# Negated scores, a norm on ACT and other PSUM banks in the second attention of a two-layer kernel

## The chip, the cores and the metric

One core of a Trainium2 chip runs the whole kernel. The metric is the device time of one execution, in microseconds (us): 925.64 as the median of 3 runs (924.66 to 926.27) before the change.

## The reference, cut to what matters

`x` is 8 batches of 128 rows of 256 channels. Four sublayers follow one another, each on the layer norm of what came before, each added to it: a WKV recurrence, an attention with eight experts, a second attention, and 32 experts. The change is in the second attention:

```python
def _layernorm(x, eps=1e-05):
    return (x - mean(x)) / sqrt(var(x) + eps)

q = _w8a8_linear(x, wq, bq)        # 16 heads of 16 channels
k = cond @ wk.T + bk               # 128 keys for each batch
v = cond @ wv.T + bv
scores = einsum('bhnd,bhld->bhnl', q, k) / sqrt(16) + mask[:, None]
attn = softmax(scores, axis=-1)
o = einsum('bhnl,bhld->bhnd', attn, v)
return _w8a8_linear(o, wo, bo)
```

`_w8a8_linear` takes each row's largest magnitude over 127 as a step, rounds the row to whole steps, multiplies it with a weight that is rounded likewise, and scales the result back by both steps.

## The kernel before, in words

The kernel is a row of stages, each a block with a program written out for every engine. An engine works through its own list in order; semaphores are the only link between engines. The stage of the change is `cross_stage` (from line 1271). Keys, values and the rounded weights are made by earlier stages.

The unit of work is a slot `n`, which stands for batch `b = n // 4` and group `g = n % 4` of four heads. `slots` calls a `step(n, b, g)` for every slot, and each engine has a `step` of its own that lists what it does in that slot, for this batch and for its neighbours. So the order of work is set by hand, in these five lists (GpSimd has a plain loop over batches).

What happens to a batch `b`, in order, with its lines before the change:

- GpSimd fetches the expert rows (`fetch`, L1476). DVE adds them to `x` and takes mean and variance (`combine`, L1544 to L1547), in slot 0 two batches ahead. GpSimd turns the variance into 1/sqrt (`spread`, L1481, L1483). DVE makes the normed rows (`normal`, L1551), finds the widest value (`widest`, L1555 to L1557) and rounds (`round_rows`, L1560, L1561).
- PE transposes the rounded rows (`turn_y`, L1400), ACT copies them out less the rounding constant (`yqT_copy`, L1348), PE multiplies by the weight (`project`, L1406), ACT scales (`q_scale`, L1352), PE transposes (`turn_q`, L1412), ACT adds the bias (`qT_copy`, L1358). That is `qT`, ready one batch ahead.
- GpSimd lays out the keys times a scale (`keys`, L1487, the tile `kz`), and the values (`values`, L1492, `vz`). PE makes all scores of the batch in eight matmuls (`scores`, L1424; the profile shows sixteen), into four PSUM banks, one for each group.
- For each group DVE adds the mask and takes each row's maximum in the same operation (`masked`, L1567, `sm` and `high`), then negates the four maxima (L1571, `negmax`). ACT takes the exponent with `negmax` as bias (`exps`, L1365, `probs`). PE transposes the probabilities (`turn_p`, L1434), two slots later, into one of two banks in turn. ACT copies them out (`pT_copy`, L1371). PE multiplies them with the values (`mix`, L1444), three slots later, and sums the four groups of a batch in one bank.
- DVE divides by the sum (`normalise`, L1575, L1576), which frees the mix's bank. `widest`, `round_rows`, `turn_y`, `yqT_copy` and `project` follow once more for the output projection, `scale_rows` (L1582) scales it, GpSimd adds it to `x` (`add_bias` L1496, `add_rows` L1501), and DVE takes the moments for the next stage (`moments`, L1586, L1587).

PSUM has eight banks: 7, 6, 1 and 0 hold the scores of groups 0 to 3; 2 and 3 the transposed probabilities; 4 the mix; 5 the rows and projections of the query side; and 7 again the rows and projection of the output side. For that last sharing `scores` waits for `r_scaled` (the scaled rows of two batches before), and the output side's `turn_y` waits until DVE has read group 0's scores.

Of the kernel before, what the change touches and what calls it, by code (L numbers as in the profile page):

```python
# [23 lines left out]
ACT = mybir.ActivationFunctionType  # L24
# [3 lines left out]
B = 8  # L28
# [1242 lines left out]
def cross_stage(nc, k, io):  # L1271
    with Memory(nc) as m:
        stats, mv = m.sb("d_stats", [P, B, 6]), m.sb("d_mean_var", [P, B, 2])
        var_eps, rstd, power = m.sb("d_var_eps", [P, B]), m.sb("d_rstd", [P, B]), m.sb("d_power", [P, 1])
        y_pair = (k.z, k.xa)
# [14 lines left out]
        high, negmax = m.sb("d_high", [P, 2, GROUPS, HG]), m.sb("d_negmax", [P, 2, GROUPS, HG])  # L1290
# [4 lines left out]
        p_bank, o_bank = banks[2:4], banks[4][:, 0:H1 * WITH_SUM].rearrange("p (h d) -> p h d", h=H1)  # L1295
        row_bank = (banks[5], banks[7])
# [23 lines left out]
        def slots(step):  # L1320

            for n in range(-2 * GROUPS, (B + 2) * GROUPS + 3):
                step(n, n // GROUPS, n % GROUPS)
# [6 lines left out]
        with nc.Block() as block:  # L1330
# [9 lines left out]
            def _(act):  # L1340
# [20 lines left out]
                def exps(b, g):  # L1361
                    act.wait_ge(max_done, GROUPS * b + g + 1)
                    wait_past(act, pT_made, GROUPS * (b - 2) + g + 1)
                    for h in range(HG):
                        t = act.activation(probs[b % 2][:, g, h, :], sm[b % 2][:, g, h, :], ACT.Exp, bias=negmax[:, b % 2, g, h:h + 1])  # L1365
                    t.then_inc(exp_done, 1)

                def pT_copy(n, b, g):
                    act.wait_ge(pT_made, n + 1)
                    wait_past(act, mixed, n - GROUPS + 1)  # L1370
                    act.activation(pT[g][:, :, :], p_bank[n % 2][:, :].rearrange("p (h s) -> p h s", h=HG), ACT.Copy).then_inc(pT_out, 1)  # L1371

                def step(n, b, g):
                    if has(b):
                        exps(b, g)
                    if g == 0 and has(b + 1):
                        q_scale(b + 1)
                    if g == 1 and has(b - 2):
                        yqT_copy(b - 2, 1)
# [4 lines left out]
                    lagging(pT_copy, n - 2)  # L1384
# [4 lines left out]
            def _(pe):  # L1389
                pe.wait_ge(consts_in, 48)  # L1390

                def turn_y(b, which):
                    pe.wait_ge(yq_done[which], b + 1)
                    if which == 0:
                        wait_past(pe, qT_out, b)
                    else:
                        pe.wait_ge(sm_done, GROUPS * min(b + 2, B - 1) + 1)
                        wait_past(pe, r_scaled, b)
# [16 lines left out]
                def scores(b):  # L1415
# [3 lines left out]
                    wait_past(pe, r_scaled, b - 2)  # L1419
# [10 lines left out]
                def turn_p(n, b, g):  # L1430
                    pe.wait_ge(exp_done, n + 1)
                    wait_past(pe, pT_out, n - 1)
                    for h in range(HG):
                        t = pe.transpose(p_bank[n % 2][:, P * h:P * (h + 1)], probs[b % 2][:, g, h, :], k.ident[:, :])  # L1434
# [34 lines left out]
            def _(pool):  # L1469
# [62 lines left out]
            def _(dve):  # L1532
# [16 lines left out]
                def normal(b):  # L1549
                    dve.wait_ge(rstd_done, b + 1)  # L1550
                    dve.tensor_scalar(y[:, b, :], k.x1[:, b, :], mv[:, b, 0:1], rstd[:, b:b + 1], ALU.subtract, ALU.mult).then_inc(y_made, 1)  # L1551
                    dve.wait_ge(y_made, b + 1)

                def widest(b, which):
                    then(dve.tensor_reduce(top[:, which, b:b + 1], y[:, b, :], AX.X, ALU.max, apply_absolute_value=True))  # L1555
# [544 lines left out]
```

## Time and profile before

| what | value |
|---|---|
| median of the runs shown | 925.64 us |
| the profiled execution's own time | 925.29 us |
| its span, from first to last instruction | 923.3 us |
| busy in the span: PE, DVE, ACT, POOL | 749.8, 537.7, 380.4, 380.1 us |
| mean granted TensorE clock | 0.9 |
| idle time of ACT before `exps` (L1365) | 33.9 us |
| `exps`: 128 operations | 40.8 us, 392 ns each |

A row of the profile names the engine, the line of the kernel, the operation and its output and input tiles. Busy time is the sum of an engine's instructions; idle time is that just before them, with the instruction that ended it behind `<-`. The granted clock is the share of full speed that TensorE was given, mean over the stretch.

### The profile page before, as it was taken

The numbers are of one execution on the slowest core, as the hardware profiler recorded it, in microseconds if no ns is written. First come the engines' busy times: TensorE is split into PE (matmuls) and PEld (weight loads), VectorE is DVE, ScalarE is ACT, GpSimd is POOL, SyncE is SP. The second block draws the span as 40 slices with busy tenths as digits, with TensorE's granted clock in tenths as the row PEclk, the third lists the DMA queues.
The fourth block names the chain that finished last, engine by engine and source line by source line (L and its number), as shares of the span: only waits on it lengthen the run. The fifth ranks groups of instructions, "written<-read, shape, count | busy, mean of one in ns | idle before, by whom it ended". The sixth has DMA issues, their size and how long they took to land. (4 is left out here: it accounts for less than half of the span.)

```text
span 923.3 us, 14301 instructions
## 1 busy us (share of the span) xinstructions
PE 749.8 (81%) x4535; PEld 644.9 (70%) x4535; DVE 537.7 (58%) x1521; ACT 380.4 (41%) x946; POOL 380.1 (41%) x335
## 2 busy tenths in 40 slices
PE   5416899999997507999999972777849879999996
PEld 4215788888886406888888861566638669988885
DVE  6985786766664572333333326688654767634344
ACT  6804555555554343333333332676734211122210
POOL 0023653433432385359860006343023247754542
PEclk9857999999999557999999995789878999999999
DMA  9023000000000931769770002000012186324411
GB/s 319 2 69 105 1 1 2 1 1 1 1 1 8 361 110 40 268 237 335 242 271 30 29 19 74 24 14 12 1 37 86 51 193 167 87 84 120 115 29 46
DMA packets 38167, 83.02 MB, mean 90 GB/s; under 512 B 6256, under 2 KB 18928, under 8 KB 38032
## 3 DMA queue, kind: packets, MB, share of 16 engines
q1 hardware_dynamic: 25072, 57.73, 19.6%
q0 software_dynamic: 5856, 17.96, 5.7%
q10 hardware_dynamic: 7168, 6.43, 2.2%
q8 instruction: 40, 0.66, 0.3%
q14 instruction: 31, 0.25, 0.1%
HBM read 75.81 MB, written 9.31 MB: 92 GB/s over the span
## 5 line engine op out<-in xcount | busy, mean ns | idle before, releaser
L85 POOL TENSOR_TENSOR e_h_lo<-e_hid,e_h_hi 128x512 fp32r<-128x512 f32 x48 | 67.7, 1410 | 88.8 <-DVE e_h_hi L1974 88.8
L1762 ACT ACTIVATE e_silu<-e_ring 128x512 f32<-128x512 f32 x48 | 28.7, 598 | 139.8 <-PE e_ring L94 139.8
L1902 DVE TENSOR_TENSOR e_gated<-e_ring,e_silu 128x512 f32<-128x512 f32 x48 | 33.2, 691 | 86.9 <-PE e_ring L94 84.7
L92 PE MATMUL e_ring<-e_yT_hi,e_w_hi 128*128 128x512 f32 x192 | 76.9, 401 | 5.6 <-DVE e_gated L1902 3.4
L680 POOL TENSOR_TENSOR probs_n<-probs,rinv 128x512 f32<-128x512 f32 x32 | 33.3, 1040 | 109.6 <-DVE rinv L752 109.6
L93 PE MATMUL e_ring<-e_yT_lo,e_w_hi 128*128 128x512 f32 x192 | 76.4, 398 | 0.0
L94 PE MATMUL e_ring<-e_yT_hi,e_w_lo 128*128 128x512 f32 x192 | 76.0, 396 | 0.0
L898 POOL TENSOR_TENSOR c_w_lo<-c_w_lo,c_w_hi 128x1024 fp32r<-128x1024 f32 (+2 forms) x36 | 74.9, 2112 | 2.5 <-DMA c_w_hi<-in_pack 2.4
L92 PE MATMUL gu_ps<-c_w_hi,xT_hi 128*128 x184 | 73.7, 400 | 1.3 <-DVE xT_lo L85 1.1
L1241 DVE TENSOR_TENSOR hid<-gu_ps,silu 128x256 f32<-128x256 f32 x92 | 35.8, 389 | 59.6 <-ACT silu L967 59.6
L94 PE MATMUL gu_ps<-c_w_hi,xT_lo 128*128 x184 | 68.1, 370 | 0.0
L93 PE MATMUL gu_ps<-c_w_lo,xT_hi 128*128 x184 | 68.0, 369 | 0.0
L92 PE MATMUL e_acc<-e_w_hi,e_h_hi 128*128 128x256 f32 x192 | 56.1, 292 | 7.8 <-POOL e_h_lo L85 7.8
L967 ACT ACTIVATE silu<-gu_ps 128x256 f32<-128x256 f32 x92 | 32.8, 356 | 70.5 <-PE gu_ps L94 70.4
L85 POOL TENSOR_TENSOR e_w_lo<-pack,e_w_hi 128x768 fp32r<-128x768 f32 x24 | 44.6, 1860 | 29.4 <-ACT e_w_hi L1747 29.4
L674 POOL TENSOR_TENSOR rot<-by_cos,by_sin 128x512 f32<-128x512 f32 x40 | 51.0, 1283 | 11.8 <-DVE by_sin L735 9.1
L93 PE MATMUL e_acc<-e_w_lo,e_h_hi 128*128 128x256 f32 x192 | 55.8, 291 | 0.0
L94 PE MATMUL e_acc<-e_w_hi,e_h_lo 128*128 128x256 f32 x192 | 55.7, 290 | 0.0
L1365 ACT ACTIVATE d_probs<-sm,d_negmax 128x128 f32<-128x128 f32 x128 | 40.8, 392 | 33.9 <-DVE d_negmax L1571 33.9
L85 DVE TENSOR_TENSOR hidT_lo<-hidT_ps,hidT_hi 128x512 fp32r<-128x512 f32 (+1 forms) x46 | 28.7, 625 | 39.4 <-ACT hidT_hi L973 37.6
L519 ACT ACTIVATE probs<-s_ps,negmax 128x128 f32<-128x128 f32 x128 | 45.1, 371 | 4.3 <-DVE negmax L745 4.3
L92 PEld LDWEIGHTS e_ring<-e_yT_hi,e_w_hi 128*128 128x128 f32 x192 | 36.9, 192 | 13.3 <-DVE e_gated L1902 3.8
(315 smaller groups left out, 2298.2 us busy)
## 6 DMA issues: line engine op xcount, KB each, us to landing
c_w_lo<-in_pack SPq DMA_DIRECT2D x32, 512.0 KB, 6.3
c_w_hi<-in_pack POOLq DMA_DIRECT2D x20, 512.0 KB, 6.9
pack<-in_pack SPq DMA_DIRECT2D x24, 384.0 KB, 3.3
e_share<-c_rows SPq DMA_DIRECT2D x16, 384.0 KB, 5.2
e_share<-c_rows SPq DMA_DIRECT2D x16, 256.0 KB, 5.3
c_w_lo<-in_pack SPq DMA_DIRECT2D x8, 384.0 KB, 9.0
x_slots<-in_zeros SPq DMA_DIRECT2D x1, 2944.0 KB, 11.6
y_slots<-ys ACTq DMA_DIRECT2D x23, 128.0 KB, 2.0
```

The costliest lines, as they stand in the source:

```text
L85: return eng.tensor_tensor(out, x, high.bitcast(fp32), ALU.subtract)
L92: pe.matmul(out, sh, mh, start=first, stop=False, skip_group_check=True)
L93: pe.matmul(out, sh, ml, start=False, stop=False, skip_group_check=True)
L94: return pe.matmul(out, sl, mh, start=False, stop=last, skip_group_check=True)
L519: act.activation(probs[g % 2][:, h, :], s_ps[g % 2][:, h, :], ACT.Exp, bias=negmax[:, G0 * g + h:G0 * g + h + 1], accum_out=rsum[:, G0 * g ...
L674: pool.tensor_tensor(rot[i][:, :, :], by_cos[i][:, :, :], by_sin[i][:, :, :], ALU.add).then_inc(rot_done, 1)
L680: pool.tensor_tensor(pn[g % 2][:, :, :], probs[g % 2][:, :, :], rinv[:, G0 * g:G0 * (g + 1)].unsqueeze(2).to_broadcast([P, G0, P]), ALU.mu ...
L898: return eng.tensor_tensor(piece(w_lo, e, i), piece(w_lo, e, i).bitcast(fp32), piece(w_hi, e, i).bitcast(fp32), ALU.subtract)
L967: act.activation(silu[n % 2][:, 0:UPS[q]], gu_ps[q][:, :, :].rearrange("p r s -> p (r s)")[:, 0:UPS[q]], ACT.Silu)\
L1241: dve.tensor_tensor(hid[:, C * q:C * q + UPS[q]], gu_ps[q][:, :, :].rearrange("p r s -> p (r s)")[:, UPS[q]:2 * UPS[q]], silu[n % 2][:, 0: ...
L1365: t = act.activation(probs[b % 2][:, g, h, :], sm[b % 2][:, g, h, :], ACT.Exp, bias=negmax[:, b % 2, g, h:h + 1])
L1902: dve.tensor_tensor(gated[n % EARLY_HALVES][:, :], bank(n, 1)[:, :], silu[n % 2][:, :], ALU.mult).then_inc(gated_done, 1)
```

## The change

- *Scores.* The factor that `keys` multiplies in is negated on the host, so the scores come out negated. DVE negates the mask once, before its first slot. `masked` adds it and takes the minimum, `least`, and `exps` computes exp(-1.0 * sm + least) on ACT. The negation of the maxima and its semaphore are gone; ACT waits for `sm_done` itself.
- *Norm.* GpSimd's `spread` also makes `negmean` and `shift` = -mean/sqrt(var + eps). ACT makes the normed rows as x * rstd + shift, in slot 1, in place of DVE.
- *Banks.* Transposed probabilities have bank 2 alone, so `turn_p` waits for the copy of the group just before. The output side's rows and projection have bank 3, and both waits of the sharing are gone.
- *Order.* On PE the mix of a batch's group 0 moves from the end of slot 3 to behind the next batch's scores. On ACT `pT_copy` comes first in a slot and `exps` last. On DVE `moments` goes from slot 2 to slot 1, and `widest` of the new rows from slot 1 to slot 2.

The core of the diff:

```diff
-        p_bank, o_bank = banks[2:4], banks[4][:, 0:H1 * WITH_SUM].rearrange("p (h d) -> p h d", h=H1)
-        row_bank = (banks[5], banks[7])
+        p_bank, o_bank = banks[2], banks[4][:, 0:H1 * WITH_SUM].rearrange("p (h d) -> p h d", h=H1)
+        row_bank = (banks[5], banks[3])
...
                 def exps(b, g):
-                    act.wait_ge(max_done, GROUPS * b + g + 1)
+                    act.wait_ge(sm_done, GROUPS * b + g + 1)
...
-                        t = act.activation(probs[b % 2][:, g, h, :], sm[b % 2][:, g, h, :], ACT.Exp, bias=negmax[:, b % 2, g, h:h + 1])
+                        t = act.activation(probs[b % 2][:, g, h, :], sm[b % 2][:, g, h, :], ACT.Exp, bias=least[:, b % 2, g, h:h + 1], scale=-1.0)
...
+                def normal(b):
+                    act.wait_ge(shift_done, b + 1)
+                    act.activation(y[:, b, :], k.x1[:, b, :], ACT.Identity, bias=shift[:, b:b + 1], scale=rstd[:, b:b + 1]).then_inc(y_made, 1)
...
                 def step(n, b, g):
-                    if has(b):
-                        exps(b, g)
+                    lagging(pT_copy, n - 2)
                     if g == 0 and has(b + 1):
                         q_scale(b + 1)
-                    if g == 1 and has(b - 2):
-                        yqT_copy(b - 2, 1)
+                    if g == 1:
+                        if has(b - 2):
+                            yqT_copy(b - 2, 1)
+                        if has(b + 2):
+                            normal(b + 2)
...
-                    lagging(pT_copy, n - 2)
+                    if has(b):
+                        exps(b, g)
...
                 def turn_y(b, which):
                     pe.wait_ge(yq_done[which], b + 1)
-                    if which == 0:
-                        wait_past(pe, qT_out, b)
-                    else:
-                        pe.wait_ge(sm_done, GROUPS * min(b + 2, B - 1) + 1)
-                        wait_past(pe, r_scaled, b)
+                    wait_past(pe, qT_out if which == 0 else r_scaled, b)
...
                     wait_past(pe, sm_done, GROUPS * b)
-                    wait_past(pe, r_scaled, b - 2)
...
                 def turn_p(n, b, g):
                     pe.wait_ge(exp_done, n + 1)
-                    wait_past(pe, pT_out, n - 1)
+                    wait_past(pe, pT_out, n)
...
                 def step(n, b, g):
-                    if g == 0 and has(b):
-                        scores(b)
+                    if g == 0:
+                        if has(b):
+                            scores(b)
+                        lagging(mix, n - GROUPS)
                     lagging(turn_p, n - 2)
...
-                    if g == 3 and has(b + 2):
-                        turn_y(b + 2, 0)
-                    lagging(mix, n - 3)
+                    if g == 3:
+                        if has(b + 2):
+                            turn_y(b + 2, 0)
+                    else:
+                        lagging(mix, n - 3)
...
                     pool.wait_ge(var_done, b + 1)
+                    pool.tensor_scalar(negmean[:, b:b + 1], mv[:, b, 0:1], -1.0, None, ALU.mult)
                     pool.tensor_tensor(rstd[:, b:b + 1], var_eps[:, b:b + 1], power[:, :], ALU.pow).then_inc(rstd_done, 1)
+                    pool.wait_ge(rstd_done, b + 1)
+                    pool.tensor_tensor(shift[:, b:b + 1], negmean[:, b:b + 1], rstd[:, b:b + 1], ALU.mult).then_inc(shift_done, 1)
...
-                        t = dve.tensor_tensor_reduce(sm[b % 2][:, g, h, :], s_bank[g][:, P * h:P * (h + 1)], mask[:, b, :], 1.0, NEG,
-                                                     ALU.add, ALU.max, high[:, b % 2, g, h:h + 1])
+                        t = dve.tensor_tensor_reduce(sm[b % 2][:, g, h, :], s_bank[g][:, P * h:P * (h + 1)], mask[:, b, :], 1.0, -NEG,
+                                                     ALU.add, ALU.min, least[:, b % 2, g, h:h + 1])
                     t.then_inc(sm_done, 1)
-                    dve.wait_ge(sm_done, GROUPS * b + g + 1)
-                    dve.tensor_scalar(negmax[:, b % 2, g, :], high[:, b % 2, g, :], -1.0, None, ALU.mult).then_inc(max_done, 1)
...
-                    if g == 1 and has(b + 2):
-                        normal(b + 2)
+                    if g == 1 and has(b - 3):
+                        moments(b - 3)
+                    if g == 2 and has(b + 2):
                         widest(b + 2, 0)
-                    if g == 2:
-                        if has(b + 2):
-                            round_rows(b + 2, 0)
-                        if has(b - 3):
-                            moments(b - 3)
+                        round_rows(b + 2, 0)
...
+                dve.wait_ge(mask_in, 16)
+                dve.tensor_scalar(mask[:, :, :], mask[:, :, :], -1.0, None, ALU.mult).then_inc(mask_neg, 1)
                 slots(step)
```

How this moves PE's list where one batch's scores follow another's work, before. In each row the output tile stands left of the arrow; `d_bank` is any of the eight banks. L1434 is `turn_p`, L1400 `turn_y`, L1444 `mix`, L1424 `scores`, L1406 `project`.

```order
L1434 MATMUL d_bank<-ident,d_probs 128x128 x4
L1400 MATMUL d_bank<-ident,d_y 128x128 x2
L1444 MATMUL d_bank<-vz,d_pT 128x136 x4
L1424 MATMUL d_bank<-kz,d_qT 128x256 x8
L1434 MATMUL d_bank<-ident,d_probs 128x128 x4
L1406 MATMUL d_bank<-w_qT,d_yqT 128x256 x2
```

The same place in the changed program, where L1437 is `turn_p`, L1404 `turn_y`, L1427 `scores`, L1447 `mix` and L1410 `project`:

```order
L1437 MATMUL d_bank<-ident,d_probs 128x128 x4
L1404 MATMUL d_bank<-ident,d_y 128x128 x2
L1427 MATMUL d_bank<-kz,d_qT 128x256 x8
L1447 MATMUL d_bank<-vz,d_pT 128x136 x4
L1437 MATMUL d_bank<-ident,d_probs 128x128 x4
L1410 MATMUL d_bank<-w_qT,d_yqT 128x256 x2
```

The scores and the mix of the batch before have changed places; all else stands as it did.

ACT's list through one batch before, from its group 0 on (L1365 `exps`, L1352 `q_scale`, L1371 `pT_copy`, L1348 `yqT_copy`, L1358 `qT_copy`):

```order
L1365 ACTIVATE d_probs<-sm,d_negmax 128x128 x4
L1352 ACTIVATE d_y<-d_bank,d_step 128x256
L1371 ACTIVATE d_pT<-d_bank 128x512
L1365 ACTIVATE d_probs<-sm,d_negmax 128x128 x4
L1348 ACTIVATE d_yqT<-d_bank,d_unmagic 128x256
L1371 ACTIVATE d_pT<-d_bank 128x512
L1365 ACTIVATE d_probs<-sm,d_negmax 128x128 x4
L1358 ACTIVATE d_qT<-d_bank,bias_col,w_step 128x128 x2
L1371 ACTIVATE d_pT<-d_bank 128x512
```

And in the changed program (L1372 `pT_copy`, L1353 `q_scale`, L1366 `exps`, L1349 `yqT_copy`, L1376 `normal`, L1359 `qT_copy`):

```order
L1372 ACTIVATE d_pT<-d_bank 128x512
L1353 ACTIVATE d_y<-d_bank,d_step 128x256
L1366 ACTIVATE d_probs<-sm,d_least 128x128 x4
L1372 ACTIVATE d_pT<-d_bank 128x512
L1349 ACTIVATE d_yqT<-d_bank,d_unmagic 128x256
L1376 ACTIVATE d_y<-x,d_shift,d_rstd 128x256
L1366 ACTIVATE d_probs<-sm,d_least 128x128 x4
L1372 ACTIVATE d_pT<-d_bank 128x512
L1359 ACTIVATE d_qT<-d_bank,bias_col,w_step 128x128 x2
L1366 ACTIVATE d_probs<-sm,d_least 128x128 x4
```

The copy of turned probabilities opens each slot, the exps close it, and the norm stands in slot 1 between the copy of turned rows and the exps.

## Rows read from the trace of the kernel before

**Rows 1.** Stages: window, us, busy by engine, TensorE clock, DMA share, GB/s; one round each.

```profile
572.60:586.20 13.60, 7.70 (x39) 5.27 (x37) 8.23 (x46) 7.37 (x22) 4.84 (x7) 0.50 0.09 26
586.20:598.00 11.80, 9.32 (x75) 7.74 (x72) 9.44 (x51) 8.33 (x24) 5.00 (x7) 0.92 0.08 24
598.00:624.10 26.10, 20.21 (x148) 17.46 (x148) 21.82 (x110) 17.38 (x50) 10.95 (x16) 0.87 0.06 16
624.10:637.40 13.30, 10.38 (x78) 8.43 (x74) 11.14 (x56) 8.69 (x25) 3.97 (x7) 0.87 0.04 11
637.40:652.10 14.70, 11.56 (x78) 8.93 (x74) 11.11 (x56) 8.69 (x25) 3.61 (x6) 0.79 0.00 1
652.10:662.20 10.10, 8.84 (x77) 7.41 (x73) 7.17 (x46) 8.11 (x24) 1.14 (x2) 0.96 0.01 2
662.20:681.90 19.70, 12.52 (x94) 10.30 (x92) 13.26 (x63) 9.09 (x25) 2.18 (x3) 0.87 0.00 1
```

**Rows 2.** Waits, 568 to 690 us: waiter, releaser, us in total, times, longest.

```profile
ACT d_probs L1365 <- DVE d_negmax L1571: 33.9, 20, 3.8
...
DVE sm L1567 <- PE d_bank L1424: 18.1, 8, 5.0
```

**Rows 3.** Timeline of DVE in batch 4's round: start, us, operation, idle before.

```profile
624.19 0.29 DVE L1567 CUSTOM_DVE_ANT_0 sm<-d_bank,d_mask 128x128 f32<-128x128 f32 x1 [1.28 <-PE d_bank L1424]
...
625.16 0.17 DVE L1571 TENSOR_SCALAR d_negmax<-d_high 128x4 f32<-128x4 f32 x1
625.24 0.35 DVE L1560 TENSOR_SCALAR d_y<-d_y,d_inv 128x256 f32<-128x256 f32 x1
...
628.41 1.06 DVE L1571 TENSOR_SCALAR d_negmax<-d_high 128x4 f32<-128x4 f32 x1
629.39 0.40 DVE L1551 TENSOR_SCALAR d_y<-x,d_mean_var,d_rstd 128x256 f32<-128x256 f32 x1
...
633.91 0.25 DVE L1575 RECIPROCAL d_rinv<-d_bank 128x16 f32<-128x16 f32 x1
...
635.50 0.48 DVE L1582 SCALAR_TENSOR_TENSOR d_y<-d_bank,d_step,step_row 128x256 f32<-128x256 f32 x1
637.49 0.29 DVE L1567 CUSTOM_DVE_ANT_0 sm<-d_bank,d_mask 128x128 f32<-128x128 f32 x1 [1.50 <-PE d_bank L1424]
```

**Rows 4.** Timeline of GpSimd (POOL) in the same round.

```profile
627.58 0.19 POOL L1481 TENSOR_TENSOR d_var_eps<-d_mean_var,eps 128x1 f32<-128x1 f32 x1 [3.15 <-DVE d_mean_var L1547]
627.85 0.58 POOL L1483 TENSOR_TENSOR d_rstd<-d_var_eps,d_power 128x1 f32<-128x1 f32 x1
628.41 1.03 POOL L1487 TENSOR_TENSOR kz<-keys,pair_mask 128x512 f32<-128x512 f32 x1
```

**Rows 5.** Timeline of PE's matmuls in the same round.

```profile
627.55 1.18 PE L1444 MATMUL d_bank<-vz,d_pT 128*128 128x136 f32 x8
628.57 0.60 PE L1434 MATMUL d_bank<-ident,d_probs 128*128 128x128 f32 x4
...
634.73 1.67 PE L1444 MATMUL d_bank<-vz,d_pT 128*128 128x136 f32 x8
636.33 1.15 PE L1424 MATMUL d_bank<-kz,d_qT 32*128 32x256 f32 x16
```

**Rows 6.** Timeline at the stage's start and in round 0: SP, DVE, PE.

```profile
554.20 0.43 SPq L1337 DMA_DIRECT2D d_mask<-in_mask  x1
...
566.83 1.13 DVE L1551 TENSOR_SCALAR d_y<-x,d_mean_var,d_rstd 128x256 f32<-128x256 f32 x1 [0.97 <-POOL d_rstd L1483]
...
570.39 2.09 PE L1424 MATMUL d_bank<-kz,d_qT 32*128 32x256 f32 x16
...
582.06 2.15 PE L1444 MATMUL d_bank<-vz,d_pT 128*128 128x136 f32 x8
```

**Rows 7.** Timeline of ACT in batch 4's round.

```profile
626.55 0.45 ACT L1352 ACTIVATE d_y<-d_bank,d_step 128x256 f32<-128x256 f32 x1
```

**Rows 8.** DMA issues of the stage: KB each, us from issue to landing.

```profile
d_mask<-in_mask SPq DMA_DIRECT2D x1, 512.0 KB, 5.0
```

More of the change, by code:

```diff
@@ L1274, in cross_stage @@
         var_eps, rstd, power = m.sb("d_var_eps", [P, B]), m.sb("d_rstd", [P, B]), m.sb("d_power", [P, 1])
+        negmean, shift = m.sb("d_negmean", [P, B]), m.sb("d_shift", [P, B])
         y_pair = (k.z, k.xa)
@@ L1289, in cross_stage @@
         pT = [m.sb(f"d_pT{i}", [P, HG, P]) for i in range(GROUPS)]
-        high, negmax = m.sb("d_high", [P, 2, GROUPS, HG]), m.sb("d_negmax", [P, 2, GROUPS, HG])
+        least = m.sb("d_least", [P, 2, GROUPS, HG])
         rinv = m.sb("d_rinv", [P, 2, H1])
@@ L1320, in slots @@
         def slots(step):
-            for n in range(-2 * GROUPS, (B + 2) * GROUPS + 3):
+            for n in range(-2 * GROUPS, (B + 3) * GROUPS):
                 step(n, n // GROUPS, n % GROUPS)
@@ L1370, in pT_copy @@
                     wait_past(act, mixed, n - GROUPS + 1)
-                    act.activation(pT[g][:, :, :], p_bank[n % 2][:, :].rearrange("p (h s) -> p h s", h=HG), ACT.Copy).then_inc(pT_out, 1)
+                    act.activation(pT[g][:, :, :], p_bank[:, :].rearrange("p (h s) -> p h s", h=HG), ACT.Copy).then_inc(pT_out, 1)
+                def normal(b):
+                    act.wait_ge(shift_done, b + 1)
+                    act.activation(y[:, b, :], k.x1[:, b, :], ACT.Identity, bias=shift[:, b:b + 1], scale=rstd[:, b:b + 1]).then_inc(y_made, 1)
                 def step(n, b, g):
-                    if has(b):
-                        exps(b, g)
+                    lagging(pT_copy, n - 2)
                     if g == 0 and has(b + 1):
                         q_scale(b + 1)
-                    if g == 1 and has(b - 2):
-                        yqT_copy(b - 2, 1)
+                    if g == 1:
[3 more added lines that the diff above has]
+                            normal(b + 2)
                     if g == 2 and has(b + 1):
@@ L1547, in combine @@
                     dve.bn_aggr(mv[:, b, :], stats[:, b, :]).then_inc(mv_done, 1)
[L1549 to L1552, printed above, removed]
                 def widest(b, which):
+                    if which == 0:
+                        dve.wait_ge(y_made, b + 1)
                     then(dve.tensor_reduce(top[:, which, b:b + 1], y[:, b, :], AX.X, ALU.max, apply_absolute_value=True))
@@ L1592, in step @@
                         if n == 0:
-                            dve.wait_ge(mask_in, 16)
+                            dve.wait_ge(mask_neg, 1)
                         masked(b, g)
@@ L2087 @@
         iota=rows(np.arange(E1, dtype=np.float32)), before=(~visible).astype(half), ones=np.ones((P, P), half),
-        pair_mask=(np.arange(P)[:, None] // HD1 % PAIR == np.arange(PAIR)[None]).astype(np.float32) * np.float32(HD1 ** -0.5),
+        pair_mask=(np.arange(P)[:, None] // HD1 % PAIR == np.arange(PAIR)[None]).astype(np.float32) * np.float32(-HD1 ** -0.5),
     )
```

6 lines of the change are left out of this document (3 added, 3 removed).

## The prediction

> **What bounds the kernel now.** I read the table of stages first, then the waits of this stage, then one round of it, engine by engine. The stage of the second attention begins with the mask's DMA at 554.20 [rows 6] and ends at 681.9. It works in rounds, one for each batch, which I count from the first masked-score row of a batch on DVE to that of the next. [rows 1] cuts the stage so: the rounds of batches 0 and 1 take 13.6 and 11.8 us, those of 2 and 3 together 26.1, then 13.3, 14.7 and 10.1, and batch 7 with the tail 19.7. The reader should see that no engine fills a round: in batch 4's 13.3 us PE is busy 10.4, DVE 11.1, ACT 8.7. So a loop of waits sets the length.
>
> [rows 2] names its parts. DVE waits 18.1 us in 8 times for scores, and ACT 33.9 us in 20 times for the negated maxima. [rows 3 to 5] show the loop in batch 4's round. DVE's normalise of batch 3 (L1575, L1576) begins at 633.91 and frees the mix bank about 0.7 later. PE's mix of batch 4's first group needs that bank and starts at 634.73. The scores of batch 5 stand behind it in PE's queue, start at 636.33, and reach DVE at 637.49, after 1.50 us of idling [rows 3]. One more loss sits in the same rows: at 628.41 the negation of four maxima takes 1.06 us where it takes 0.17 at 625.16, and ends with GpSimd's `kz`, which began at 628.41 and took 1.03 [rows 4]. ACT's exps wait for it, PE waits behind them, and the mix at 634.73 then takes 1.60 to the next row where that of 627.55 takes 1.02 [rows 5]: the granted clock of this round is 0.87 [rows 1], so part of it ran at the lower of PE's two levels (1.2 of 2.4 GHz).
>
> **Term 1, DVE's work in a full round.** I take batch 4's 13.30 us (624.19 to 637.49) and subtract: the wait for scores, 1.50; the stall of the negation, 1.06 - 0.17 = 0.89; the norm that goes to ACT, 0.40 (629.39); and four negations at 0.17, 0.68 [rows 3]. 13.30 - 3.47 = 9.83 us. A negation frees at least 0.08 (625.16 to 625.24), which would leave 10.2. Everything else on DVE stays and only changes place.
>
> **Term 2, whether the scores are then in time.** With the scores ahead of the mix, and without the wait for scaled rows (bank 7 is no longer shared), `scores` waits only for DVE's last mask of the round, `qT`, and the turn of the rows in front of it. After its last mask DVE has normalise, widest and scale to do: 633.91 to 635.99 by [rows 3], 2.1 us. From PE's scores at 636.33 to DVE's 637.49 it is 1.16 us at the higher clock level, and 2.2 at the lower (570.39 with 2.09 for the sixteen) [rows 5, 6]. So at the higher level DVE's wait is gone with 0.9 to spare; at the lower one 0.1 to 0.3 of it stays.
>
> **Term 3, ACT.** It gains one norm a round, costed by a like row (128x256, 0.45 at 626.55) [rows 7], so 8.7 + 0.45 = 9.15 busy. Neighbouring rows overlap by about 0.1, which I take as 0.4 off. The norm waits for GpSimd: 0.58 for the power and 0.19 for the sum in front of it [rows 4], now with two more small operations at about 0.19 each. GpSimd begins at 627.58, 3.4 into the round; 0.27 to the power's start, 0.2, 0.56 and 0.25 later the norm can start, 4.7 into the round. ACT would reach it at about 3.7 and idle 1.0; queued behind it are the exps of group 1, `qT` and the turned row copies. 9.15 - 0.4 + 1.0 = 9.75, just inside term 1. DVE wants the normed rows only after its third mask, 5.4 into the round; the norm ends at 5.1. It is covered by 0.3 us; without that cover each 0.1 is paid in full by DVE.
>
> **Term 4, what is late next.** Rounding of the rows (L1560) now comes 6.2 into the round, when GpSimd has just finished the bias and copies `vz` or starts to fetch rows. A DVE tensor_scalar beside GpSimd's work was held to its end once [rows 3, 4]. Bounds: nothing, or the 0.9 of that row. I take 0.3 in each full round. The Trainium skill, "SBUF — State Buffer", section "SBUF: two separate sides", says that VectorE and GpSimd share a port pair which whoever comes first keeps for its whole instruction. By that rule alone the fetches would cost the whole 0.9 in each of rounds 0 to 3, and the sum would come out 2.4 us longer.
>
> PE's own work in a round at the higher level: four mixes at 1.02, four turns of probabilities at 0.60, scores 1.15, and about 2.0 for projections and turns of rows, 9.6 us at the most, since rows overlap [rows 5]. One bank for turned probabilities makes a turn wait for the copy before it. ACT's order puts that copy first in its slot, ahead of the exps, so it is out a slot before PE asks for it; I price it at 0, covered by the exps of that slot. Without that cover it is one copy and one turn a slot, 4 x 1.1 = 4.4 a round.
>
> **Term 5, round by round.** Full rounds are 9.8 + 0.3 = 10.1. Rounds 2 and 3: 26.1 - 20.2 = 5.9 saved. Round 4: 13.3 - 10.1 = 3.2. Round 5: 14.7 - 10.1 = 4.6. Round 0 runs at 0.50 of the clock [rows 1]: PE's mix at 582.06 (2.15 us) leaves the front of the scores, and the norm's stall of 1.1 goes, so 13.6 becomes 10.5, 3.1 saved (2.2 to 3.6). Round 1 starts on a slow PE and ends near 10.4: 1.4 saved. Round 6 has no combine, norm or rounding of new rows; there ACT's 8.1 busy [rows 1] is the floor: 10.1 to 8.3, 1.8 saved. Batch 7 and the tail are a chain through exps, turn, copy, mix, normalise and projection in which nothing is removed: 0, between 1.0 gained and 1.0 lost. Together 20.0 saved.
>
> **Term 6, the start.** DVE must negate the mask (128x1024) before its first combine. The mask's DMA is issued at 554.20 and lands 5.0 later [rows 6, 8], at 559.2; the first combine follows at about 559.6, by the same trace. L1560's 0.35 for 256 columns [rows 3] gives between 0.6 and 1.4; I take 0.7. The norm chain of batch 0 gains two GpSimd operations and a hop, 0.5. Batch 1's chain is longer by the same, but its norm no longer meets `kz` (1.13 at 566.83 against 0.40) [rows 3, 6]: 0. That is 1.2 lost, bounds 0.6 and 2.4.
>
> **Sum.** 20.0 - 1.2 = 18.8 saved. Against the profiled execution's own 925.29 us (span 923.3, 2.0 around it) that is 906.5. The median of the runs shown, 925.64, lies 0.35 above that execution, which I leave out.
>
> **Rivals.** *B, PE sets the round.* PE does not keep the higher level: its waits get shorter but do not vanish. With busy times as now (10.4 in a round at 0.87 of the clock) and 1.2 us of waits a full round is 11.6. Savings: round 0 2.0, round 1 0.8, rounds 2 and 3 2.9, round 4 1.7, round 5 3.1, round 6 0.5, less 1.2 at the start: 9.8, so 915.5 us. For it: rounds at 0.87 and 0.79 today. Against it: batch 6's round, whose PE waits are shorter, has 0.96 [rows 1]. The Trainium skill, "TensorE: Matmul & The Clock Gate", section "A second HAM failure mode: psum-queue depth-cycling", says that frequent short idling of PE between groups of matmuls, while it cycles through banks, lets its clock swing. By that rule B is what happens; the 0.96 of batch 6 speaks against it here.
>
> *C, no change.* `qT` comes late: ACT's queue has the norm, waiting for GpSimd, ahead of it, and the scores wait for `qT`. For this ACT would have to be 5 us later than the 7.3 into the round that I work out. Then rounds stay near 13 and the time 925.
>
> *D, slower.* PE stays at the lower level through most of the stage. A round then is scores 2.09, four mixes at 2.15, four turns at 1.1 (twice 0.60, less overlap) and 3.3 for the rest, 18.4 us [rows 5, 6]. The price is (share at the lower level) x (18.4 - 8.5) on PE's 8.5 us without overlaps; it decides from a share of 0.47, where PE reaches 13.1. At a share of 0.55 rounds are 13.9, six of them, with the start +6: 931. Throughout it would be over 955. Only round 0 shows such a clock today, with PE mostly idle; a queue that always has work does not.
>
> **How the numbers follow.** Forecast 0.80, B 0.13, C 0.03, D 0.04. The forecast's own range: saved between 15 (term 4 at 0.9 in five rounds, the start at 2.4) and 23.5 (no stalls, round 0 at its best, the tail 1.0 better), 901.8 to 910. The range reaches on to B with half a us: 901 to 916. A measurement of this kernel tells 0.2% (1.9 us) from no change. Faster by more than that: forecast and B, 0.93. Within: C, 0.03. Slower: D, 0.04.
>
> **What would show it.** Right: first masks of neighbouring batches 10 us apart from batch 1 to 6; no or little DVE idling before them; a granted clock above 0.9 in those rounds; ACT idle before the norm about 1.0; first mask of batch 0 near 573.8. Term 4 shows as L1567 (the changed file's rounding) at over 0.35. B shows as DVE waiting for scores with PE busy and a clock still under 0.9. The forecast is wrong if ACT has no idle time and DVE waits, for normed rows or for scores, in every round: then ACT is the bound and term 3 was too small.

## The result, and the profile after

The changed kernel takes 904.27 us as the median of 4 runs (900.74 to 907.18), beside 925.95 for the kernel before: a ratio of 0.9759, 95% interval 0.9732 to 0.9787. The profiled execution took 900.74, with a span of 898.7. The forecast was 906.5, range 901 to 916.

I measure the stage by itself from here on, from its first DMA on SP to the end of the last moments on DVE. It took 128.9 us before and 105.6 after: 23.3 of the 24.55 us between the two profiled executions. The rest lies outside, where executions differ anyway: in the traces of this study the stage begins between 551.3 and 555.4 us, and what follows it takes 240.2 to 246.9 us.

The table of stages after, one batch's round in a row (columns as in [rows 1]; the last window runs 0.9 past its round of 7.5):

```profile
573.70:583.60 9.90, 5.75 (x31) 3.39 (x29) 6.39 (x41) 7.63 (x23) 5.29 (x9) 0.50 0.14 40
583.60:592.40 8.80, 8.10 (x75) 7.00 (x72) 7.64 (x46) 7.39 (x22) 5.13 (x9) 1.00 0.04 9
592.40:601.90 9.50, 8.48 (x77) 7.52 (x78) 8.65 (x49) 9.33 (x28) 5.57 (x10) 1.00 0.13 35
601.90:611.70 9.80, 8.49 (x78) 7.54 (x78) 9.32 (x52) 9.35 (x29) 5.94 (x10) 1.00 0.11 30
611.70:621.50 9.80, 8.29 (x77) 7.36 (x76) 9.31 (x52) 9.10 (x28) 3.91 (x8) 1.00 0.04 13
621.50:631.50 10.00, 8.27 (x76) 7.30 (x76) 9.32 (x52) 9.36 (x29) 3.90 (x8) 1.00 0.01 2
631.50:640.00 8.50, 8.27 (x78) 7.47 (x77) 7.34 (x52) 8.13 (x26) 1.80 (x3) 1.00 0.00 0
```

Against [rows 1], batch 4's 13.3 us became 9.8 and batch 5's 14.7 became 10.0. PE has the full clock from batch 1 on, where it had 0.79 to 0.96. DVE's busy time in a full round fell from 11.1 to 9.3 us and ACT's rose from 8.7 to 9.1 or 9.4.

DVE's timeline in batch 4's round after, to be read beside [rows 3]:

```profile
611.78 0.28 DVE L1574 CUSTOM_DVE_ANT_0 sm<-d_bank,d_mask 128x128 f32<-128x128 f32 x1
...
612.62 0.35 DVE L1567 TENSOR_SCALAR d_y<-d_y,d_inv 128x256 f32<-128x256 f32 x1
...
617.10 0.41 DVE L1562 TENSOR_REDUCE d_top<-d_y 128x1 f32<-128x256 f32 x1
...
617.94 0.54 DVE L1567 TENSOR_SCALAR d_y<-d_y,d_inv 128x256 f32<-128x256 f32 x1
...
619.56 0.25 DVE L1580 RECIPROCAL d_rinv<-d_bank 128x16 f32<-128x16 f32 x1
...
621.15 0.48 DVE L1587 SCALAR_TENSOR_TENSOR d_y<-d_bank,d_step,step_row 128x256 f32<-128x256 f32 x1
621.55 0.28 DVE L1574 CUSTOM_DVE_ANT_0 sm<-d_bank,d_mask 128x128 f32<-128x128 f32 x1
```

No row has a wait behind it: 9.77 us of one instruction after the other, so DVE's own list is the length of this round. A group of four masks takes 0.84 to the next operation (611.78 to 612.62) where it took 1.05 with the negation (624.19 to 625.24): 0.21 each.

PE's timeline where the scores stand, beside [rows 5]:

```profile
618.73 0.63 PE L1437 MATMUL d_bank<-ident,d_probs 128*128 128x128 f32 x4 [1.45 <-ACT d_pT L1372]
619.43 0.41 PE L1404 MATMUL d_bank<-ident,d_y 128*128 128x128 f32 x2
619.79 1.15 PE L1427 MATMUL d_bank<-kz,d_qT 32*128 32x256 f32 x16
620.86 1.19 PE L1447 MATMUL d_bank<-vz,d_pT 128*128 128x136 f32 x8
```

The scores start 0.2 after DVE's last mask and land before DVE wants them at 621.55. PE idles 1.45 us before that, for ACT's copy of the one bank, and nobody pays for it. ACT and GpSimd in the same round:

```profile
616.34 0.60 ACT L1376 ACTIVATE d_y<-x,d_shift,d_rstd 128x256 f32<-128x256 f32 x1 [0.61 <-POOL d_shift L1493]
```

```profile
616.26 1.04 POOL L1497 TENSOR_TENSOR kz<-keys,pair_mask 128x512 f32<-128x512 f32 x1
617.25 0.72 POOL L1506 TENSOR_TENSOR x<-x,bias_row 128x256 f32<-128x256 f32 x1
617.92 0.40 POOL L1502 COPY vz<-vals 128x256 f32<-128x256 f32 x1
```

ACT idles 0.61 before the norm. `kz` now runs beside masks and the reduction, which it does not hold. Only the rounding at 617.94 is held, 0.54 for 0.35, while GpSimd copies `vz`; that is so in the rounds of batches 3 to 5 (0.51 to 0.54), while rounds 0 to 2 lose at most 0.1 to it.

The start of the stage, DVE's timeline:

```profile
558.93 0.86 DVE L1623 TENSOR_SCALAR d_mask<-d_mask 128x1024 f32<-128x1024 f32 x1 [0.94 <-DMA d_mask<-in_mask]
...
563.73 0.42 DVE L1562 TENSOR_REDUCE d_top<-d_y 128x1 f32<-128x256 f32 x1 [2.21 <-ACT d_y L1376]
...
573.76 0.29 DVE L1574 CUSTOM_DVE_ANT_0 sm<-d_bank,d_mask 128x128 f32<-128x128 f32 x1 [2.90 <-PE d_bank L1427]
```

### The profile page after: what moved, and what is told of

Same layout as the page of the kernel before. It is cut to its first block and busy times, and to the rows that moved or that the text cites. A ratio compares the mean times of both kernels' runs of the same rounds, so it can differ in the third digit from the quotient of the medians.

```text
span 898.7 us, 14279 instructions
## 1 busy us (share of the span) xinstructions
PE 734.1 (82%) x4535; PEld 634.2 (71%) x4535; DVE 525.2 (58%) x1482; ACT 384.2 (43%) x954; POOL 383.5 (43%) x351
## 3 DMA queue, kind: packets, MB, share of 16 engines
q1 hardware_dynamic: 25072, 57.73, 20.5%
## 5 line engine op out<-in xcount | busy, mean ns | idle before, releaser
L92 PEld LDWEIGHTS e_acc<-e_w_hi,e_h_hi 128*128 128x128 f32 x192 | 38.1, 199 | 10.6 <-POOL e_h_lo L85 9.3
## 6 DMA issues: line engine op xcount, KB each, us to landing
x_slots<-in_zeros SPq DMA_DIRECT2D x1, 2944.0 KB, 11.6
```

The lines of the kernel that those rows point to most:

```text
L92: pe.matmul(out, sh, mh, start=first, stop=False, skip_group_check=True)
```

## The experiments

In the expectations, T stands for the prediction's own account, as far as it stood when the run was planned, and a rival for what would be seen if another cause were at work. Lengths come from one trace each: from the first DMA to batch 0's first mask (start), from first mask to first mask (rounds of batches 0 to 6), from batch 7's first mask to the end (tail). Times are medians. The ratio is to runs of the kernel before on the same chip, whose medians were 924.4 to 926.2, so kernels are compared by their ratios. What follows the stage differs by several us from trace to trace, so the gain of a stage and that of a median can part; where they do, both are given.

| kernel | start | rounds of batches 0 to 6 | tail | stage | us | ratio to before (95%) |
|---|---|---|---|---|---|---|
| before | 19.7 | 13.6 11.8 13.1 13.1 13.3 14.7 10.0 | 19.6 | 128.9 | 925.6 | |
| changed | 21.2 | 9.9 8.8 9.6 9.8 9.8 10.0 7.5 | 19.1 | 105.6 | 904.3 | 0.976 (0.973 to 0.979) |
| 1 negation alone | 20.3 | 13.2 11.4 11.9 12.3 12.3 12.4 9.8 | 19.4 | 123.1 | 919.9 | 0.992 (0.990 to 0.995) |
| 2 norm alone | 20.7 | 11.9 11.2 12.4 12.4 12.8 12.5 10.1 | 19.2 | 123.2 | 922.9 | 0.996 (0.994 to 0.998) |
| 3 banks and mix alone | 19.8 | 13.0 11.5 12.8 13.3 12.2 12.2 9.7 | 20.3 | 124.7 | 921.9 | 0.996 (0.992 to 0.999) |
| 4 changed, mix back | 21.1 | 11.4 10.2 10.6 10.9 12.5 11.1 8.2 | 18.4 | 114.4 | 912.9 | 0.986 (0.983 to 0.988) |
| 5 banks, mix, ACT's order | 19.8 | 10.7 10.0 11.3 12.0 11.7 11.8 8.7 | 19.1 | 115.0 | 911.3 | 0.984 (0.982 to 0.986) |
| 6 changed, ACT's order back | 21.2 | 11.2 10.7 11.1 11.3 11.3 11.1 9.5 | 20.1 | 117.2 | 916.0 | 0.989 (0.988 to 0.991) |
| 7 changed, more on DVE | 21.1 | 9.9 9.0 9.6 10.2 10.5 10.2 9.2 | 18.9 | 108.6 | 904.5 | 0.976 (0.975 to 0.978) |
| 8 changed, more on ACT | 21.1 | 11.3 10.9 10.5 10.5 10.5 10.5 9.5 | 20.5 | 115.1 | 912.4 | 0.985 (0.983 to 0.986) |
| 9 changed, negation back | 20.7 | 10.1 9.4 10.2 11.1 10.9 10.7 7.4 | 18.9 | 109.3 | 909.7 | 0.983 (0.980 to 0.986) |
| 10 changed, norm back | 20.3 | 9.3 9.0 9.7 10.3 10.1 10.1 7.5 | 19.1 | 105.4 | 901.2 | 0.974 (0.971 to 0.977) |
| 11 changed, banks back | 21.1 | 9.8 10.1 11.9 11.4 12.1 11.5 11.2 | 18.5 | 117.5 | 917.2 | 0.991 (0.988 to 0.994) |
| 12 changed, start mended | 19.9 | 9.8 9.7 9.4 9.7 9.6 9.6 7.5 | 19.4 | 104.7 | 900.0 | 0.973 (0.970 to 0.975) |

### 1 to 3: each part alone on the kernel before

Run 1 makes only the edits to scores, mask, minimum, `exps` and the negation. Run 2 makes only `spread`, `normal` on ACT and DVE's new places for `moments` and `widest`. Run 3 makes only the banks with their waits and the mix behind the scores.

> The kernel before with negated scores and their minimum alone. T (DVE's list is on the loop, and GpSimd's kz holds one DVE operation a round): four negations go, 0.2 us each, 0.8 a round, but kz still begins as DVE leaves the second mask, and now holds the norm (L1551 near 1.1) as it held the negation. So 0.6 to 0.9 a round, about 6 us in all, less 0.5 to 1 for the mask at the start: 919 to 921. Rival S (the stall belongs to the negation alone): it goes too, 1.7 a round, and the time is 913 to 915.

> The kernel before with the norm on ACT alone (and moments and widest moved as the change moves them). T: 0.4 a round off DVE, the negation stays held by kz (1.06 in one slot a round), the start 0.7 later: 923 to 925. Rival S2 (the norm on DVE was what made the exps late): more than 4 us gained.

> The kernel before with the banks and the mix behind the scores alone. T: DVE's wait for scores, 1.3 to 2.9 in a full round, goes and nothing else: full rounds of 11.8 us, 914 to 917, TensorE clock above 0.9. The sum of the gains of this run and the two others is then 5 to 7 us short of the whole change's, which is the stall that goes only with both edits of DVE. Rival R (PE's clock, and with it the new order, carries the gain): within 3 us of the changed kernel, 902 to 907. Rival N (one bank for turned probabilities costs what the order wins, as ACT's old order copies last): no gain.

Run 1 gained 5.9 us of the stage, as T said, and rival S fell. The norm took the negation's place under `kz`, in GpSimd's and DVE's timelines of run 1:

```profile
616.21 1.03 POOL L1487 TENSOR_TENSOR kz<-keys,pair_mask 128x512 f32<-128x512 f32 x1
```

```profile
616.35 1.04 DVE L1551 TENSOR_SCALAR d_y<-x,d_mean_var,d_rstd 128x256 f32<-128x256 f32 x1
```

Run 2 gained 5.8 us of the stage, where T had said 1 to 2. The median of ten executions gained only 2.6, as what follows the stage took 246.9 us in this trace against 241.5 before. What is clear is that most of the stall went. The negation behind the second mask was not held, with 0.17 at 625.04, in run 2's trace, with `kz` begun at 625.50.

```profile
625.04 0.17 DVE L1579 TENSOR_SCALAR d_negmax<-d_high 128x4 f32<-128x4 f32 x1
```

```profile
624.50 0.22 POOL L1491 TENSOR_SCALAR d_negmean<-d_mean_var 128x1 f32<-128x1 f32 x1
...
625.50 1.04 POOL L1498 TENSOR_TENSOR kz<-keys,pair_mask 128x512 f32<-128x512 f32 x1
```

GpSimd's two new small operations put `kz` off by about 0.5 us, past the end of the negation. The longest of run 2's 32 negations took 0.55, against 1.06 before. So a cost I counted (two small operations) was also what removed most of the stall, and S2's reason, late exps behind the norm, is not needed for the gain.

Run 3 gained 4.3 us of the stage and 3.6 in the median where T wanted 9 to 12. In the rounds of batches 4 and 5 it did what T says: DVE's wait for scores fell to 0.36 and the round to 12.2. In the rounds of batches 0, 1 and 3 DVE still waited 4.35, 1.58 and 0.99 for scores, and in that of batch 2 1.26 for the mix. PE's timeline shows what had come in (batch 4's round):

```profile
631.75 0.63 PE L1429 MATMUL d_bank<-ident,d_probs 128*128 128x128 f32 x4 [2.15 <-ACT d_pT L1371]
...
634.41 0.63 PE L1429 MATMUL d_bank<-ident,d_probs 128*128 128x128 f32 x4 [0.88 <-ACT d_pT L1371]
634.88 0.38 PE L1396 MATMUL d_bank<-ident,d_y 128*128 128x128 f32 x2
635.19 1.15 PE L1419 MATMUL d_bank<-kz,d_qT 32*128 32x256 f32 x16
```

With one bank each turn of probabilities waits for ACT's copy of the group before, and ACT's old order makes that copy last, behind exps that wait for DVE. The turn at 634.41 then holds back the scores. The three gains sum to 16.0 us of stage against 23.3 for the whole. That is the gap T had forecast, but not for T's reason (the stall): ACT's order was in none of the three.

### 4: the mix back ahead of the scores

```diff
-                    if g == 0:
-                        if has(b):
-                            scores(b)
-                        lagging(mix, n - GROUPS)
+                    if g == 0 and has(b):
+                        scores(b)
...
-                    else:
-                        lagging(mix, n - 3)
+                    lagging(mix, n - 3)
```

> The changed kernel with the mix put back ahead of the scores on PE. T: last mask, normalise 0.75, mix 1.03, scores 1.16 and two hops make 3.1 where DVE itself needs 2.1: DVE waits 1.0 a round for scores, full rounds 10.8, 6 to 7 us slower than the changed kernel. Rival R2 (with DVE's list shorter, the order no longer matters): within 1.5 us of it.

Full rounds of 10.6 to 11.1 but for batch 4's, each with DVE waiting 1.00 for scores: T's 10.8 and its reason. The stage is 8.8 us longer, above the 6 to 7 expected. Batch 4's round took 12.5, at a granted clock of 0.86 where its neighbours had 1.00:

```profile
617.80:630.30 12.50, 10.07 (x76) 8.53 (x76) 9.38 (x51) 9.09 (x26) 3.91 (x8) 0.86 0.00 0
630.30:641.40 11.10, 8.41 (x75) 7.28 (x76) 9.44 (x51) 9.09 (x26) 3.88 (x8) 1.00 0.01 2
```

In that round the mix and the scores on the loop ran at PE's lower level, 2.00 and 1.94 us where its other rounds have 1.17 and 1.15, and DVE's wait is 2.63 instead of 1.00. PE's timeline, then DVE's:

```profile
626.42 2.00 PE L1447 MATMUL d_bank<-vz,d_pT 128*128 128x136 f32 x8 [0.54 <-issue]
628.35 1.94 PE L1427 MATMUL d_bank<-kz,d_qT 32*128 32x256 f32 x16
```

```profile
630.31 0.29 DVE L1570 CUSTOM_DVE_ANT_0 sm<-d_bank,d_mask 128x128 f32<-128x128 f32 x1 [2.63 <-PE d_bank L1427]
```

R2 has fallen.

### 5 and 6: ACT's order

Run 5 adds ACT's new order to run 3. Run 6 takes it back out of the changed kernel:

```diff
                 def step(n, b, g):
-                    lagging(pT_copy, n - 2)
+                    if has(b):
+                        exps(b, g)
...
-                    if has(b):
-                        exps(b, g)
+                    lagging(pT_copy, n - 2)
```

> The banks, the mix behind the scores, and ACT's new order (copy first, exps last) on the kernel before; DVE's and GpSimd's lists as before. T, mended by the last runs (with one bank, PE's turn of probabilities waits for ACT's copy, and only ACT's new order has the copy out in time): PE's waits for the copy (2.15, 0.88 and 0.75 us in a round with the old order) shrink, DVE no longer waits for scores, full rounds are DVE's own 11.8, the stage 119 to 121 us long, the time 915 to 918. Rival (the order of ACT is of no account): as with banks and mix alone, rounds of 12.2 to 13.3.

> The changed kernel with ACT's old order (exps first in a slot, copy of turned probabilities last; the norm stays behind the output side's copy). T, mended: one bank makes PE wait for that copy, the turn of probabilities before the scores is late, DVE waits for scores in most rounds: full rounds 10.5 to 11.5, 5 to 10 us slower than the changed kernel. Rival (term 3 as predicted: the order costs nothing while the exps cover it): within 1 us.

ACT's order turns run 3's 4.3 us of stage into 13.9, at 911.3 us; it was worth more than T said, since rounds 0 and 1 gained too. In the rounds of batches 1 to 5 DVE waits for nothing, and full rounds come to 11.3 to 12.0, T's 11.8 of DVE's own list. With run 5 in place of run 3 the gains of the parts sum to 25.6 us, a little more than the whole's 23.3.

Taken out of the changed kernel, ACT's order costs 11.6 us of stage, above T's 5 to 10, with rounds of 11.1 to 11.3 inside T's range. "The order costs nothing" has fallen both ways. But T's reason carries the smaller share. DVE's timeline in batch 4's round (11.3 us, 1.5 more than changed):

```profile
626.12 0.42 DVE L1562 TENSOR_REDUCE d_top<-d_y 128x1 f32<-128x256 f32 x1 [0.77 <-ACT d_y L1376]
...
631.00 0.29 DVE L1574 CUSTOM_DVE_ANT_0 sm<-d_bank,d_mask 128x128 f32<-128x128 f32 x1 [0.40 <-PE d_bank L1427]
```

0.40 is the wait for scores behind a late turn. 0.77 is for the normed rows, which in the old order stand on ACT behind exps that wait for DVE:

```profile
623.96 1.28 ACT L1366 ACTIVATE d_probs<-sm,d_least 128x128 f32<-128x128 f32 x4 [1.13 <-DVE d_least L1574]
...
625.50 0.59 ACT L1376 ACTIVATE d_y<-x,d_shift,d_rstd 128x256 f32<-128x256 f32 x1
```

So run 6 prices ACT's order and not the one bank alone. No run has ACT's new order on the kernel before with its two banks, so how much of the order's worth needs the one bank is not shown.

### 7 and 8: more work on DVE, more work on ACT

```diff
+                    if g == 1 and has(b):
+                        if b == 0:
+                            dve.wait_ge(consts_in, 48)
+                        then(dve.bn_stats(extra[:, :], bias_row[:, :]))
```

```diff
                         if has(b + 2):
                             normal(b + 2)
+                        if has(b):
+                            for _ in range(3):
+                                act.activation(extra_copy[:, :], bias_row[:, :], ACT.Copy).then_inc(extra_done, 1)
+                                extras[0] += 1
+                                act.wait_ge(extra_done, extras[0])
```

> The changed kernel with one more operation on DVE in slot 1 of each batch (moments of the bias row into a tile that nobody reads, 0.46 us from start to start). T (DVE's own list is the length of a full round): +0.46 in each of rounds 2 to 5, less in rounds 0, 1 and 6, where DVE waits 0.4 to 2.9 anyway: the stage 2 to 3 us longer. Rival (ACT or PE is the bound): under 0.8 us.

> The changed kernel with three more operations on ACT in slot 1 of each batch, behind the norm (copies of the bias row into a tile that nobody reads, each waiting for the one before, 0.45 to 0.5 us each, 1.4 to 1.5 in all). T: ACT has 0.4 to 0.6 us of idling before the norm and the copies eat that first; the rest, 0.8 to 1.0, makes ACT the bound of a full round: rounds 10.6 to 10.8, the stage 6 to 8 us longer. Rival (ACT is the bound already): all of it, 1.4 a round, 10 to 11 us. Rival (ACT is far from the bound): under 2 us.

Run 7's rounds of batches 3, 4 and 5 grew by 0.4, 0.7 and 0.2, that of batch 2 not at all; the stage grew by 2.9. The traces show where the 0.46 went. In batch 2's round it fills a wait of 0.36 for the normed rows that the changed kernel has at 597.64; in batch 4's a new wait of 0.23 for them comes on top; in batch 5's the rounding is no longer held. So DVE's list explains each full round, but the total that T gave, 2 to 3, came out by luck: 1.6 of the 2.9 lie in batch 6's round, where PE's first mix ran at the lower level (2.18 us at 631.65) and DVE waits 2.09 for the mix instead of 0.92. The median of the whole did not move (904.5), so alone it is weak. Run 8 is clear: rounds of 10.5 with ACT filled,

```profile
595.00:645.00 50.00, 39.82 (x360) 35.27 (x361) 43.28 (x247) 49.20 (x140) 21.72 (x38) 1.00 0.06 17
```

that is 0.4 to 1.0 longer for 1.33 of work (the three copies, from 624.37 to the exps at 625.70). So ACT's own list without it is about 9.2 us, an estimate, and had some 0.6 to spare in a full round. It had less in rounds 0, 1 and 6, which grew by 1.3 to 2.1, so the stage grew by 9.5, above T's 6 to 8.

### 9 to 11: the changed kernel with one part undone

Run 9 undoes run 1's part. Run 10 puts the norm into DVE's `widest`. Run 11 undoes the banks and keeps the order, so `scores` waits again for the scaled rows:

```diff
+                        dve.wait_ge(rstd_done, b + 1)
+                        dve.tensor_scalar(y[:, b, :], k.x1[:, b, :], mv[:, b, 0:1], rstd[:, b:b + 1], ALU.subtract, ALU.mult).then_inc(y_made, 1)
...
+        p_bank, o_bank = banks[2:4], banks[4][:, 0:H1 * WITH_SUM].rearrange("p (h d) -> p h d", h=H1)
+        row_bank = (banks[5], banks[7])
...
+                    wait_past(pe, r_scaled, b - 2)
```

> The changed kernel with scores, maxima and their negation as they were before. T: four negations at 0.20 us a round on the bounding list, 0.8 a round, and the one behind the third mask falls into GpSimd's kz for up to 0.3 more; the start is 0.4 shorter. Full rounds 10.6 to 10.9, the stage 5 to 8 us longer. Rival: half of it, as ACT and PE have room to take it up.

> The changed kernel with the norm on DVE again, right ahead of widest in slot 2, and GpSimd without the two extra operations. T: 0.43 us more on the bounding list, 10.2 in rounds 3 to 5; against it the start is 0.7 shorter and rounds 0 to 2 lose DVE's wait for normed rows (0.4 to 0.5 each), so the stage ends within 0.5 to 1.5 us of the changed kernel's. Rival (the norm on ACT is worth its price in the alone test, 5 us).

> The changed kernel with two banks for turned probabilities and bank 7 shared again, both waits with it; the mix stays behind the scores. T: the scores now wait for the scaled rows, DVE's last work in a round, so DVE idles through their latency, 1.2 to 1.4 us a round: full rounds 11.0 to 11.3, the stage 7 to 9 us longer. Rival (two banks for probabilities give back what the shared bank takes): within 2 us.

Undoing the negation's part costs 3.7 us of stage, less than the 5 to 8 of T, though the medians differ by more (a ratio of 0.983 against 0.976, some 6 us), so that miss is not clear: full rounds grow by 0.6 to 1.3, but rounds 0 and 1 by 0.2 and 0.6, and the start is 0.5 shorter. Undoing the norm costs nothing: rounds 3 to 5 take 10.1 to 10.3 as T had it, and start and round 0 give it back. So the norm on ACT, with the order and banks in place, is worth 0. Undoing the banks costs 11.8, more than T's 7 to 9. DVE's timeline at the end of batch 4's round there shows the loop:

```profile
629.75 0.48 DVE L1592 SCALAR_TENSOR_TENSOR d_y<-d_bank,d_step,step_row 128x256 f32<-128x256 f32 x1
...
631.51 0.29 DVE L1579 CUSTOM_DVE_ANT_0 sm<-d_bank,d_mask 128x128 f32<-128x128 f32 x1 [1.28 <-PE d_bank L1432]
```

1.28 is the T part, and each of the rounds of batches 3 to 6 has it. The rest up to 12.1 is another wait of DVE in that round, 1.06 for the normed rows, and it comes from PE at its lower level (a granted clock of 0.86 in that round, as in run 4). PE's, ACT's and DVE's timelines:

```profile
619.34 2.15 PE L1452 MATMUL d_bank<-vz,d_pT 128*128 128x136 f32 x8
621.29 1.06 PE L1442 MATMUL d_bank<-ident,d_probs 128*128 128x128 f32 x4
```

```profile
622.39 0.60 ACT L1372 ACTIVATE d_pT<-d_bank 128x512 f32<-128x512 f32 x1 [3.24 <-PE d_bank L1442]
```

```profile
625.88 0.42 DVE L1567 TENSOR_REDUCE d_top<-d_y 128x1 f32<-128x256 f32 x1 [1.06 <-ACT d_y L1376]
```

A slow mix makes the turn late, the turn ACT's copy, and the norm stands behind that copy: 9.77 + 1.28 + 1.06 = 12.11, the whole round. The rival of run 11, that two banks give back what the shared bank takes, has fallen.

### 12: a version with its start mended

```diff
+                    if n == -1:
+                        dve.wait_ge(mask_in, 16)
+                        dve.tensor_scalar(mask[:, :, :], mask[:, :, :], -1.0, None, ALU.mult).then_inc(mask_neg, 1)
...
+                        if b + 2 == 0:
+                            dve.wait_ge(rstd_done, 1)
+                            dve.tensor_scalar(y[:, 0, :], k.x1[:, 0, :], mv[:, 0, 0:1], rstd[:, 0:1], ALU.subtract, ALU.mult).then_inc(y_made, 1)
...
+                    pool.tensor_scalar(negmean[:, b:b + 1], mv[:, b, 0:1], -1.0, None, ALU.mult)
                     pool.wait_ge(var_done, b + 1)
-                    pool.tensor_scalar(negmean[:, b:b + 1], mv[:, b, 0:1], -1.0, None, ALU.mult)
```

> The changed kernel with three edits of its start: the mask is negated in slot -1 of DVE, while it waits for the first scores; batch 0's norm is DVE's; GpSimd negates the mean ahead of its wait. T: the first mask comes 1.2 to 1.5 us earlier and DVE's waits for normed rows in rounds 0 to 2 shrink by 0.1 each: the stage 1.3 to 1.9 us shorter, 902 to 904, a gain that five rounds can barely show. Rival (the start is bound by the gathered rows and batch 1's chain): under 0.5 us.

The edits of ACT's step (no norm for batch 0) and the removal of the old negation are left out above. The start is 1.24 us shorter, as T said, but round 1 is 0.9 longer. The first mix behind its scores, in PE's timeline of run 12, ran at the lower clock level (granted clock 0.54 from 584.0 to 586.1); in the changed kernel it took 1.20:

```profile
584.00 2.12 PE L1447 MATMUL d_bank<-vz,d_pT 128*128 128x136 f32 x8
```

ACT's copy then waits 2.34 for its turn where it waited 1.41, and DVE 1.45 for the normed rows where it waited 0.52. The stage is 1.0 shorter, where T had 1.3 to 1.9. The ratio, 0.9728 (0.9704 to 0.9752), is the lowest of the study, but its interval overlaps the changed kernel's, and so does run 10's.

## Where the prediction held, and where it did not

**The bound.** The loop DVE, normalise, mix, scores was there and opened as term 2 had it (run 4, and the missing wait at 621.55). DVE's list became the round: 9.77, of which 0.19 is a stall, against 9.83 without stalls. A full round of 10.1 was forecast; 9.6, 9.8, 9.8 and 10.0 were measured.

**Sizes that were off.** The rounds gave 24.3 us, and the tail 0.5, against 20.0 forecast. The largest single part of the gap is round 1 in term 5: I had it end near 10.4 on a slow PE, and it took 8.8, with PE at the full clock throughout, so it gave 3.0 for 1.4. Rounds 2 and 3 gave 6.8 for 5.9, round 0 3.7 for 3.1 and round 6 2.5 for 1.8; its floor was not the 8.1 of ACT's busy time, as ACT was busy 7.1 us in that round. Term 1's negation was 0.21 for 0.17, term 4's stall 0.16 to 0.19 in the rounds of batches 3 to 5 and 0.09 in that of batch 2, for 0.3. The start lost 1.4 for 1.2: 0.86 for the mask, of which DVE would have waited part anyway, and 2.38 from moments to widest where it was 1.60. The sum thus gave 18.8 saved where the medians differ by 21.7 and the profiled executions by 24.55. The range held for the median; the profiled execution, 900.74, lies just below it. The range's lower end was also mis-added: the three terms named for it are worth 1.2, 0.5 and 1.0, which makes 21.5 saved (903.8 us) and not 23.5; the median, 904.27, lies inside either.

**Term 3** had ACT idle 1.0 before the norm; it was 0.6, as ACT came there later. That the bound would be DVE held, with some 0.6 of room on ACT (run 8), not the 0.1 I worked out.

**The price of one bank** was 0 as stated, in the full rounds at least: PE waits 1.0 to 1.45 us there for the copy, and DVE's list goes on. Its cover is ACT's order, worth 9.7 us with DVE's old list (run 5 against 3) and 11.6 with the new one (run 6), where part of it is the norm's place. My figure of 4.4 a round without the cover was too high: run 6's full rounds grew by 1.0 to 1.5 in all.

**The step that failed** is the account of parts behind term 1, which took the stall of 0.89 as gone for the negation's absence. Run 1 shows that removing the negation only hands the stall to the norm (1.04 for 0.40). Run 2 shows that moving `kz` by 0.5 us removes it with the negation still there. In the sum it came out right, as both happen at once; that is luck and not insight.

**Rivals.** B fell: the granted clock is 1.00 from batch 1 to 6. The Trainium skill's rule on short idling of PE between groups of matmuls ("TensorE: Matmul & The Clock Gate", "A second HAM failure mode: psum-queue depth-cycling") would have given B, and the changed kernel's trace does not bear it out: PE idles once a round for its copy, 0.23 to 1.45 us, and keeps the higher level. Other kernels of this study did swing: runs 4, 5, 7, 9 and 11, among others, have rounds at 0.82 to 0.95, so it is not far off. Run 5's round at 0.82 took 11.7 us with no wait on DVE, so even there PE did not set the length. C and D fell with the same rows. The Trainium skill's rule that VectorE and GpSimd share a port pair which the one that comes first keeps for its whole instruction ("SBUF — State Buffer", "SBUF: two separate sides") agrees with 1.04 for the norm in run 1 and 0.54 for the rounding in the changed kernel: each ends 0.15 or 0.16 us after GpSimd's operation. Its dearer reading, a fetch held against every rounding, did not occur.

What stays open: why PE fell to its lower level in rounds of runs 4, 7 and 11 and not in the changed kernel (no experiment held the clock fixed), and what ACT's order would be worth with two banks. That DVE's list is the length of a full round rests on its timeline without waits and on runs 7, 9 and 10; no run shortened that list further.

## What to carry to other kernels

When a loop through several engines sets the length, find the queue entry that stands between two of its steps without being needed there (here a mix that waits for a bank), and move it behind. Then price each added wait together with the order of the engine it waits for: with one bank, having the copy first or last made 10 us of difference. Three parts gained 4 to 6 us each alone, a fourth (ACT's order) was worth 10 on top of one of them, and one of the three (the norm) was worth nothing once the others were in. So write down every part of a bundle, and test it by undoing parts as well as by doing them.

## What the hardware showed that I had not expected

- GpSimd's 128x512 multiply held a DVE tensor_scalar of only 128x4 for 0.89 us, and in run 1 one of 128x256, yet 128x1 ones beside GpSimd's 128x256 adds took their usual 0.15. Masks that read PSUM (0.29 at the longest in any trace here) and the reduction (0.42) were never held.
- The negation that ended 0.3 us before `kz` began (625.21 against 625.50, run 2) was not held at all, so half a microsecond of added work on GpSimd saved up to 0.9 a round on DVE.
- PE kept its full clock with one idle stretch of 1.45 us in 9.8 (changed kernel, batch 4), and ran a mix in 2.12 us instead of 1.20 where it was at the lower level (run 12). That one mix cost its round 0.9 us with no change in its instructions.
